# One product tile computed among the degrees, layer three in another order, and GpSimd held until the degrees are ready

**Profile.** The page is one execution under the profiler, slowest core; times in us unless marked ns, Lnnn a source line. Parts: engine busy times, 40 slices in busy tenths (PEclk is TensorE's granted clock), DMA queues, the critical chain, the costliest instruction groups (busy, mean ns, idle before and its releaser), DMA issues. The chain is left out here.

```text
span 314.2 us, 5740 instructions; the slowest of 8 cores (309.7 to 314.2 us)
## 1 busy us (share of the span) xinstructions
PE 270.6 (86%) x2088; PEld 181.2 (58%) x2088; DVE 223.4 (71%) x562; ACT 176.9 (56%) x383; POOL 143.9 (46%) x196
## 2 busy tenths in 40 slices
PE   0277999999999999999976998989899879989680
PEld 0155777777777779997664453534467334636330
DVE  0797899899899634978878689558666563475664
ACT  1645766766766675934786466848724412342353
POOL 2355668777767794347948722460001210010421
PEclk9995999999999999999996999999999999999987
DMA  6987456456445321017000000000000000000033
GB/s 146 336 248 280 138 150 244 143 152 242 144 134 161 111 76 62 2 15 257 0 3 0 1 2 1 0 2 0 0 3 0 0 2 0 2 0 2 0 134 134
DMA packets 7579, 26.12 MB, mean 83 GB/s; under 512 B 896, under 2 KB 1024, under 8 KB 5632
## 3 DMA queue, kind: packets, MB, share of 16 engines
q1 hardware_dynamic: 7552, 25.76, 25.0%
HBM read 23.66 MB, written 2.10 MB: 82 GB/s over the span
## 5 line engine op out<-in xcount | busy, mean ns | idle before, releaser
L538 PE MATMUL bank<-arena 128*128 128x512 f16 (+3 forms) x256 | 71.5, 305 | 3.6 <-DVE arena L1418 3.6
L979 ACT ACTIVATE arena<-bank 128x512 f16<-128x512 f32 x64 | 38.0, 594 | 28.6 <-PE bank L530 28.6
L540 PE MATMUL bank<-arena 128*128 128x384 f16 (+1 forms) x192 | 53.4, 278 | 0.0
L543 PE MATMUL bank<-arena 128*128 128x384 f16 (+1 forms) x192 | 53.3, 277 | 0.0
L530 PE MATMUL bank<-ident,y_f 128*128 128x128 f32 x256 | 40.9, 287 | 14.0 <-POOL y_f L2149 14.0
L541 PE MATMUL bank<-arena 128*128 128x128 f16 x256 | 50.0, 221 | 0.0
L1389 DVE TENSOR_REDUCE ss<-t_sb 128x8 f32<-128x1024 f32 x32 | 38.9, 1214 | 15.1 <-ACT t_sb L968 15.1
L1418 DVE TENSOR_TENSOR arena<-bank,arena 128x512 f16<-128x512 f32 x64 | 42.5, 681 | 7.2 <-ACT arena L979 7.2
L530 PEld LDWEIGHTS bank<-ident,y_f 128*128 128x128 f32 x256 | 31.6, 148 | 15.1 <-issue 12.6
L541 PEld LDWEIGHTS bank<-arena 128*128 128x128 f16 x256 | 25.4, 99 | 13.3 <-issue 1.4
L517 PE MATMUL bank<-arena 128*128 128x512 f16 (+1 forms) x100 | 31.2, 328 | 1.6 <-DVE wg_both L1961 0.8
(11 more groups left out here) (300 smaller groups left out, 659.0 us busy)
## 6 DMA issues: line engine op xcount, KB each, us to landing
o_sb<-x_turned SPq DMA_DIRECT2D x3, 1024.0 KB, 6.9
t<-x_turned SPq DMA_DIRECT2D x3, 1024.0 KB, 6.1
wg_both<-x_turned SPq DMA_DIRECT2D x3, 1024.0 KB, 5.4
wl_both<-x_turned SPq DMA_DIRECT2D x3, 1024.0 KB, 5.5
h_sb<-x_turned SPq DMA_DIRECT2D x3, 1024.0 KB, 5.2
arena<-x_own SPq DMA_DIRECT2D x2, 1024.0 KB, 8.3
h_sb<-x_turned SPq DMA_DIRECT2D x2, 512.0 KB, 7.3
o_sb<-L_gnn_W_grav SPq DMA_DIRECT2D x1, 1024.0 KB, 6.0
```

The costliest lines, as they stand in the source:

```text
L538: last = eng.matmul(S_BANK[t][:, r], hi[:, c], hi[:, r], start=first, stop=False)
L540: eng.matmul(S_BANK[t][:, off], hi[:, c], lo[:, off], start=False, stop=False)
L543: last = eng.matmul(S_BANK[t][:, off], lo[:, c], hi[:, off], start=False, stop=False)
L979: eng.activation(xn_part(q, HI, b), XT_BANK[n % len(XT_BANK)][:, :], ACT.Copy).then_inc(xnhi_done, 1)
```

**Old kernel.**

| | us |
|---|---|
| time before, median of 3 (315.98 to 316.51) | 316.2 |
| time of the profiled execution | 316.12 |
| its span on the slowest core, core 6 | 314.2 |
| spans of the eight cores | 309.7 to 314.2 |
| TensorE busy with matmuls | 270.6 (86%) |
| VectorE busy | 223.4 (71%) |
| ScalarE busy | 176.9 (56%) |
| GpSimd busy | 143.9 (46%) |

**Computes.**

```python
# layer 0: top-k graph with symmetric degree scaling
A = jnp.where(mask, mean_sim, 0.0)
deg = A.sum(axis=0)
dinv = jnp.where(deg > 0, jax.lax.rsqrt(deg), 0.0)
An = dinv[:, None] * A * dinv[None, :]
out = jnp.einsum('sd,sbl->dbl', An, xw) + bias
# layers 1 and 2
out = jnp.einsum('bnf,nm->bmf', x, support * kernel) + bias
# layer 3
z_l = h @ W_lang.T; z_g = h @ W_grav.T; v = h @ W_V.T
A_l = jnp.maximum(zn @ zn.T, 0.0) * not_eye        # zn: z_l by its norm
A_g = jnp.exp(-d2 / (2 * sigma * sigma)) * not_eye # d2: squared distances of z_g
K = w_l * row_stochastic(A_l) + (1 - w_l) * row_stochastic(A_g)
out = (K @ v) @ W_O.T
x = layernorm(x + out)
```

**Patch.** Tile M0 of `product(2, ...)` is computed in two halves, one ahead of `degrees()` and one ahead of `spread_degrees()`, into bank 1; the degrees move into columns of bank 5. M0's high part is written by ScalarE just after the table load, its low part by VectorE just ahead of the wait for the spread degrees. `xw(1, 0)` follows `spread_degrees()`, and `xw(1, 1)` follows the first group's spreads. On GpSimd, the low parts of group 1's x now wait for the ten degree steps (`dg_link`), and the remaining work there is reordered. The bias matmuls of layer 2 are interleaved with the products. In layer three, products M1 to M3, transposes, u products and the matching work on ScalarE and VectorE are reordered; for group 1, VectorE takes over the rectified rows in one operation (before, ScalarE's Relu and GpSimd's product with `adj_off`) and writes K itself, row by row (before, one VectorE product and one GpSimd addition). `u_product(1, 3)` now stands ahead of `turn_k(1)`.

The diff, cut to its core; in the long reordered lists context lines are left out:

```diff
@@ -345,7 +346,7 @@
         assert NGA % XA == 1
-        DEG_BANK = bank[1]
+        DEG_AT = slice(2 * T, 3 * T)
         RS_LINKS, DG_LINKS = 5, 10
...
@@ -378,8 +379,9 @@
         SHIFT_BANK = bank[6]
-        XW_BANK = [bank[2], bank[4], bank[3], bank[7], bank[0], bank[6], bank[7], bank[5]]
-        OWN = [bank[1], bank[2], bank[3], bank[4]]
+        FIRST_M_BANK = bank[1]
+        XW_BANK = [bank[2], bank[4], bank[3], bank[7], bank[0], bank[5], bank[7], bank[5]]
+        OWN = [bank[2], bank[4], bank[3], bank[1]]
         LATE = [bank[1], bank[2], bank[5], bank[7]]
...
@@ -413,7 +415,7 @@
         WIDE_ORDER = ([("G", 0, j) for j in range(T)] + [("L", 0, j) for j in range(T)]
-                      + [("M", 0, 0), ("M", 0, 1), ("M", 0, 2), ("G", 1, 0), ("G", 1, 1), ("M", 0, 3), ("G", 1, 2), ("G", 1, 3)]
+                      + [("M", 0, 1), ("M", 0, 2), ("G", 1, 0), ("M", 0, 3), ("G", 1, 1), ("G", 1, 2), ("G", 1, 3)]
                       + [("U", 0, b) for b in ROWS] + [(kind, 1, j) for kind in "LU" for j in range(T)])
...
@@ -616,9 +618,9 @@
                 if k == 2:
-                    if 0 in some:
+                    if d > 0:
                         wide_free(wide_at("M", 0, d))
-                    dst = WIDE("M", 0, d)
+                    dst = WIDE("M", 0, d) if d > 0 else FIRST_M_BANK
                 else:
...
@@ -628,13 +630,13 @@
                 if T - 1 in some:
-                    last.then_inc(prod_done if k < 2 else pe_wide, 1)
+                    last.then_inc(pe_wide if k == 2 and d > 0 else prod_done, 1)
...
                 for t in range(T):
-                    last = eng.matmul(DEG_BANK[:, t:t + 1], a_sum[:, t * P:(t + 1) * P], ones[:, 0:1],
+                    last = eng.matmul(FOUND_BANK[:, DEG_AT.start + t:DEG_AT.start + t + 1], a_sum[:, t * P:(t + 1) * P], ones[:, 0:1],
                                       start=True, stop=True)
...
@@ -651,12 +653,12 @@
                 eng.wait_ge(xlo_done, n + 1)
-                if 3 <= n < 6:
+                if 3 <= n < 5:
                     eng.wait_ge(prod_used, n + 3)
-                elif n == 6:
-                    eng.wait_ge(xwlo_done, 4)
-                elif n == 7:
+                elif n == 5:
                     eng.wait_ge(anhi_done, T)
+                elif n >= 6:
+                    eng.wait_ge(xwlo_done, 2 * n - 8)
                 for t in range(T):
...
@@ -684,7 +686,9 @@
                     eng.wait_ge(xwlo_done, G * g + b + 1)
-                    if g == 1 and b >= 2:
+                    if (g, b) == (0, 3):
+                        eng.wait_ge(prod_used, 2 * T + 1)
+                    elif g == 1 and b >= 2:
                         eng.wait_ge(t_added[1], added_at("A", b - 2) + 1)
...
@@ -701,17 +705,17 @@
-            def lay_bias(layer, g):
+            def lay_bias(layer, g, some=ROWS):
                 eng.wait_ge(bias_done, layer)
-                for b in ROWS:
+                for b in some:
                     if layer == 2:
...
                     elif b < 2:
-                        h_made(eng, 0, b)
+                        h_made(eng, 0, (3, 0)[b])
                     else:
...
@@ -827,10 +833,9 @@
             def turn_k(g):
-                eng.wait_ge(k_done, g + 1)
-
...
                 for b in ROWS:
+                    eng.wait_ge(k_done, 1 if g == 0 else b + 2)
                     c = slice(b * P, (b + 1) * P)
...
@@ -865,15 +870,17 @@
             xw(0, 3)
+            product(2, 0, triangle=False, some=range(2))
             degrees()
+            product(2, 0, triangle=False, some=range(2, T))
+            spread_degrees()
             xw(1, 0)
-            spread_degrees()
-            xw(1, 1)
...
             spread(0, 3)
+            xw(1, 1)
             xw(1, 2)
...
@@ -882,9 +889,13 @@
             spread(1, 1)
-            lay_bias(2, 0)
-            for b in ROWS:
-                mix(2, 0, b)
+            lay_bias(2, 0, (0, 1))
+            mix(2, 0, 0)
+            mix(2, 0, 1)
+            lay_bias(2, 0, (2,))
+            mix(2, 0, 2)
+            lay_bias(2, 0, (3,))
+            mix(2, 0, 3)
             spread(1, 2)
...
@@ -906,50 +917,55 @@
-            lay_bias(2, 1)
-            for b in ROWS:
-                mix(2, 1, b)
+            lay_bias(2, 1, (0, 1))
+            mix(2, 1, 0)
+            mix(2, 1, 1)
+            lay_bias(2, 1, (2,))
+            mix(2, 1, 2)
+            lay_bias(2, 1, (3,))
+            mix(2, 1, 3)
...
-            product(2, 0, triangle=False)
+            turn_h(1, 0)
+            product(2, 1, triangle=False)
...
-            turn_h(1, 0)
...
-            product(2, 1, triangle=False)
+            product(2, 2, triangle=False)
...
-            product(2, 2, triangle=False)
...
-            yt(GRAV, 1, 1)
...
+            yt(GRAV, 1, 1)
...
+            turn_k(0)
...
-            turn_k(0)
+            ku(0, 0)
...
-            ku(0, 0)
+            ku(0, 1)
...
-            ku(0, 1)
+            ku(0, 2)
...
-            ku(0, 2)
...
-            u_product(1, 0)
+            u_product(1, 0, range(2))
...
-            u_product(1, 1)
+            u_product(1, 0, range(2, T))
+            u_product(1, 1, range(2))
...
+            u_product(1, 1, range(2, T))
...
+            u_product(1, 3)
...
-            u_product(1, 3)
...
@@ -1216,6 +1232,10 @@
+            def first_product_hi():
+                eng.wait_ge(prod_done, 2 * T + 1)
+                eng.activation(m_hi[:, 0, :], FIRST_M_BANK[:, :], ACT.Copy, scale=M_SCALE).then_inc(mhi_done, 1)
+
...
@@ -1271,6 +1291,7 @@
             eng.preload_act_table_set("natural_log_exp_and_others")
+            first_product_hi()
...
@@ -1290,8 +1310,9 @@
             root_of("ln0", 0)
+            xw_split(1, 1)
+            weights_split(1, 0)
             xw_split(1, 2)
-            weights_split(1, 0)
             for b in ROWS:
...
@@ -1330,47 +1351,45 @@
+            ht_split(1, 0)
+            product_hi(1)
...
-            product_hi(0)
-            ht_split(1, 0)
...
+            product_hi(2)
...
-            product_hi(1)
-            rectify(0)
...
-            product_hi(2)
+            rectify(0)
...
+            product_hi(3)
...
-            product_hi(3)
...
+            turned_split(kt_hi[:, :], "K", 0, K_SCALE)
...
-            turned_split(kt_hi[:, :], "K", 0, K_SCALE)
...
+            deviations("K", 0, 0)
...
+            deviations("K", 0, 1)
...
-            deviations("K", 0, 0)
...
-            deviations("K", 0, 1)
...
+            deviations("K", 0, 2)
...
-            deviations("K", 0, 2)
+            deviations("K", 0, 3)
+            root_of("ln3", 0)
...
-            rectify(1)
...
-            deviations("K", 0, 3)
+            output(0, (0, 1))
...
-            root_of("ln3", 0)
...
+            u_split(1, 3)
...
-            output(0, (0, 1))
-            u_split(1, 3)
...
@@ -1747,6 +1766,9 @@
+            eng.wait_ge(mhi_done, 1)
+            eng.scalar_tensor_tensor(out=m_lo[:, 0, :], in0=FIRST_M_BANK[:, :], scalar=M_SCALE, in1=m_hi[:, 0, :],
+                                     op0=ALU.mult, op1=ALU.subtract).then_inc(prod_used, 1)
             eng.wait_ge(db_done, 1)
...
@@ -1886,6 +1908,13 @@
+            def rectified_rows(g):
+
+                eng.wait_ge(sum_ready, g + 1)
+                eng.wait_ge(kl_done, g)
+                eng.scalar_tensor_tensor(out=tiles(a_l[:, :]), in0=tiles(diag[:, :]), scalar=0.0,
+                                         in1=bcast_mid(adj_off[:, :], G), op0=ALU.max, op1=ALU.mult).then_inc(al_ready, 1)
+
...
@@ -1947,10 +1976,17 @@
                                               in1=rstd[:, g, 4, :], op0=ALU.mult, op1=ALU.mult))
-                if g > 0:
-                    eng.wait_ge(k_done, g)
-                eng.tensor_tensor(tiles(k_l[:, :]), tiles(a_l[:, :]), bcast_last(coef[:, g, 1, :], P),
-                                  ALU.mult).then_inc(kl_done, 1)
+                if g == 0:
+                    eng.tensor_tensor(tiles(k_l[:, :]), tiles(a_l[:, :]), bcast_last(coef[:, g, 1, :], P),
+                                      ALU.mult).then_inc(kl_done, 1)
+                else:
+                    eng.wait_ge(kg_done, g + 1)
+                    eng.wait_ge(pe_tr, tr_at("K", g - 1) + 1)
+                    eng.memset(held[:, 0:1], 0.0)
+                    for b in ROWS:
+                        c = slice(b * P, (b + 1) * P)
+                        eng.scalar_tensor_tensor(out=k_sb[:, c], in0=a_l[:, c], scalar=coef[:, g, 1, b:b + 1],
+                                                 in1=k_g[:, c], op0=ALU.mult, op1=ALU.add).then_inc(k_done, 1)
...
@@ -2055,55 +2091,55 @@
+            ht_rest(1, 0)
...
-            m_rest(0)
-            ht_rest(1, 0)
+            m_rest(1)
...
-            m_rest(1)
+            m_rest(2)
...
+            ht_rest(1, 2)
+            ht_rest(1, 3)
...
-            ht_rest(1, 2)
-            ht_rest(1, 3)
-            m_rest(2)
+            yt_rest(GRAV, 1, 0)
```

(78 more changed lines are left out.)

**After the run.** The edit saved 2.8% of the run time.

The changed kernel takes 307.39 us (median of four runs, 306.39 to 308.23) against 316.12 us in the same comparison. The ratio is 0.9721, with a 95% interval of 0.9683 to 0.9759: 8.7 us faster.

A forecast was written before the change was run, and what follows sets the result against it. From the degrees to the end TensorE sets the pace, except where it waits for short chains. Gains of 2.6 + 1 + 1 + 2.5 = 7.1 us, less 0.8, make 6.3 us, or 309.9 us; range 306.5 to 313.5 us.

The forecast's parts named there:

- M0 off layer three, 2.6 us: Layer three: M0's 12 matmuls of 512 columns leave a stretch where TensorE is nearly always busy, landing in idle time: 2.6 us.
- The front, about 1 us gained: Around the degrees: graph starts 0.4 us sooner, a held clock shortens the first spread some 1.3 us, `xw(1, 1)` takes 0.66 back.
- GpSimd's wait: Degree steps: the wait should free them, the one of 1.07 us falling to about 0.15; little survives behind M0's low part.
- Layer two's biases, 1 us: Layer two: interleaving the biases with the products closes perhaps 1 us of waits in both groups.
- 0.8 us off for new waits in layer three: Layer three: M0 also filled waits there and the reordered list may wait elsewhere, so 0.8 us is subtracted.
- The rival forecast of 318 us: Layer three without its filler, VectorE loaded more: new 2 us waits at several sums, clock falls; slower by over 0.2%: 0.05.
- The end, 2.5 us: At K's transposes: K ready early from VectorE, last u product fills the 2.75 us wait, first sum follows directly: about 2.5 us.

**Why the time came out inside the forecast, and where its sum was wrong.**

The prediction was 309.9 us, in a range of 306.5 to 313.5; measured were 307.39 us against 316.12. The direction and the size held, but several terms were wrong. That the number fell into the range is in part luck: the new order gave 5.1 us between the second shift and group 1's half distances that the sum did not have, and M0's move, the front and the end gave less than their 6.1 us.

**The main cause** is the new order of layer three. With that order undone (the lists of all four engines in layer three and the old way of making group 1's K; M0 still computed among the degrees) the kernel took 312.77 us, 5.4 of the 8.7 us. TensorE had waited there mostly for VectorE's low parts, which free the banks for the next product: 5.2 us of waits for VectorE in that kernel in 214 to 275 us, 0.8 us in the changed one. The stretch from layer one's shift of group 1 to the transposes of that group's half distances (the first step of its distances) took 62.2 us before, 54.1 us after, and 59.2 us with the order undone.

**M0 off layer three, 2.6 us.** The size of the piece was right: put back, it lengthened its stretch by 2.6 us. As a term of the sum it was wrong: the whole kernel then took 307.96 us, only 0.6 us more, within the noise (1.5 us more on the median core of the profiled executions, from the search to the end). M0 was not free in the front: with it put back, the front took 24.7 us instead of 26.3.

**The front, about 1 us gained.** This step failed; the front, from the search's count to layer one's first shift, took 0.6 us more (25.7 to 26.3). Its first half was right: the degree steps got 1.2 us shorter, little of that survived, and the first spread came 0.4 us sooner, because VectorE had to write M0's low part first. The second half, that a busier TensorE may hold its clock and save 1.3 us in the first spread, did not come true on seven cores of eight. The mean clock of the front did rise, from 0.87 to about 0.94 on most cores, but what was left of the fall lay under the first spread, where TensorE has most to do. Behind the transposes of the degrees TensorE waited 0.75 and 1.42 us, and the clock fell from full rate, 2.4 GHz, to half of it, 1.2 GHz: a 128x512 matmul then follows the last one after 0.43 us instead of 0.22. The eighth core held it and reached layer one's biases 1.7 us ahead of most others, counted from the search; of this it lost 0.9 us again before the shift and 0.4 us more in layers one and two. So the clock alone was worth 0.8 us in the front and less further on. With M0's low part moved behind the graph rows, the wait of 1.42 us shrank to 0.08 us, all eight cores held the clock, the front took 24.5 us, and the kernel 304.19 us. The Trainium skill says on the page "TensorE: Matmul & The Clock Gate", section "What's actually happening", that the throttled state is the default and activity releases it. This case agrees as far as its rows go: the granted clock was 0.83 to 0.91 in 170 to 180 us on the seven cores, and 1.00 on all eight once the wait was gone.

**GpSimd's wait.** The prediction took the long degree step to be GpSimd's doing. That was right: 1.07 us with GpSimd busy on x, 0.16 us with GpSimd held back, 1.07 us again with its old list. The Trainium skill's page "SBUF — State Buffer", section "SBUF: two separate sides", describes an exclusive lock on the port pair that the two engines share, which a VectorE operation with two SBUF inputs needs when the GpSimd operation reads SBUF. The trace agrees: the long step has two such inputs and ended at 166.97 us, as GpSimd's four low parts did (166.95 us), while the three steps shortly before it, which read PSUM, took 0.15 us each beside the same GpSimd work. In the kernel before, core 6:

```profile
162.45 4.50 POOL L2238 TENSOR_TENSOR arena<-arena 128x512 f16<-128x512 f32 x4 [3.85 <-DVEq L1701]
```

```profile
165.40 0.15 DVE L1723 TENSOR_SCALAR dcol<-bank 128x4 f32<-128x4 f32 x1
```

For the time of the changed kernel GpSimd's wait was worth nothing: with GpSimd's old list the kernel took 306.74 us, 0.65 us less and within the noise, because the graph waited for M0's low part either way. With M0 put back into layer three, GpSimd still held back and the x products in their new places, the first spread came 1.4 us sooner than in the kernel before (8.46 against 9.84 us after the search's count), so where nothing else stands ahead of the graph the wait may well pay; no run undid it there.

**Layer two's biases, 1 us.** In the changed kernel TensorE no longer waits in the middle of these biases. Before, the four waits came to 2.5 us in the two groups (0.81, 0.55, 0.63 and 0.55 us). Layers one and two up to the second shift became 0.9 us shorter. No run took this part alone, so its share is read from the traces only.

**0.8 us off for new waits in layer three.** This step failed, and by most: the waits shrank instead. Between the two groups' half-distance transposes TensorE's waits went from 4.2 to 0.6 us. That M0 had filled waits there did not show either: with M0 put back they stayed at 0.6 us. The rival forecast of 318 us, that layer three opens waits of 2 us and the clock falls in them, came true in one place only, ahead of group 1's language gram (below). The prediction had allowed for waits there but gave the reordered list no credit, since it did not follow which low part each product waited for.

**The end, 2.5 us.** From K's transposes to the end it was 2.3 us shorter, as foreseen: the last u product fills the old wait. But the stretch before it, from group 1's half distances to K's transposes, grew by 1.9 us, to 23.4 us. On two cores, which held their clock, it grew by 0.7 us only, to 22.2 us: the u product's 2.6 us and a longer wait for the gram (1.95 against 1.42 us) against the 2.75 us of wait that is gone make 0.4 of it. On the other six the clock fell to half after that wait of 1.95 us, which is for a low part ahead of the language gram, and the stretch took 23.3 to 23.5 us:

```profile
core 0: us, PE busy (x) PEld busy (x) DVE busy (x) ACT busy (x) POOL busy (x), PEclk, DMA share, GB/s
276.00:286.00 10.00, 10.00 (x70) 6.45 (x69) 6.95 (x20) 3.80 (x8) 2.47 (x4) 0.89 0.12 43
core 2: us, PE busy (x) PEld busy (x) DVE busy (x) ACT busy (x) POOL busy (x), PEclk, DMA share, GB/s
276.00:286.00 10.00, 9.71 (x74) 5.71 (x72) 8.24 (x26) 4.02 (x9) 3.17 (x4) 1.00 0.23 78
```

So this step, 2.5 us, failed as a whole on most cores: from group 1's half distances to the end, 37.4 became 37.1 us, and 35.8 and 36.0 us on the two that held the clock. The forecast had named a fall of the clock, but behind K's transposes and not ahead of them. That K's new way on VectorE is not needed for what was gained is shown by the kernel with K made as before: 305.84 us, with K ready 1.7 us ahead of need. That the last u product's place is what filled the wait follows from this and from the old order, where it stands behind and TensorE waits 2.74 us; no run moved it alone.

What stays open: how the order of TensorE and that of ScalarE share the 3 us in layer three's middle that VectorE's list does not explain, why the clock outlasts the same wait of 1.95 us on some cores and in some kernels and not in others, and what the wait of GpSimd is worth once M0's low part is out of the graph's way.

**What to carry to other kernels.**

A piece of work moved into idle time brings its evacuation along: M0's matmuls fitted the gap, but its copy out of PSUM stood ahead of the critical chain on VectorE, and the front gave back 1.6 of the 2.6 us that the move had won. With the copy behind that chain the kernel was 3.2 us faster; 1.5 us of it were there by the second shift, and 1.2 us came from a clock that held near the end, for a reason that the runs don't show. When products rotate through few banks, list for each product which low part frees its bank, and put those low parts ahead of the small dependent steps: here the order of all four engines together was worth more than every other part (5.4 of 8.7 us), and VectorE's list was 2.1 of the 5.1 us in its stretch. Judge a wait on TensorE by the granted clock behind it as well, on all cores: behind waits of 0.75 and 1.42 us its fall cost 0.8 us, and behind one of 1.95 us it cost 1.2 us.

**What the runs showed of the hardware.**

The clock's fall is not the same for the same program: in one profiled execution of the changed kernel, seven cores had 0.66 to 0.81 granted in 170 to 175 us and one had 1.00, with the same instructions. After the wait of 1.95 us ahead of the language gram, six cores fell to 0.91 over 265 to 285 us and two stayed at 1.00; in two of the experiments' kernels (M0's low part behind the graph; VectorE's list alone as before in layer three's middle) all eight stayed at 1.00. Part of the spread between runs of one kernel may come from this; the runs don't separate it.

A VectorE step of 128x4 with two inputs in SBUF took 1.07 us while GpSimd worked on low parts of 128x512, and 0.16 us with GpSimd idle; two later steps of that kind took 0.47 and 0.58 us against 0.17 and 0.15.
